# Writing out the batch loops of five stages of a two-layer kernel

### Which function is being tuned?

```python
xn = layernorm(x)
x = x + attention(xn) + experts0(xn)       # 16 heads of 8; shared expert + top 3 of 15 experts
xn = layernorm(x)
x = x + state_space(xn) + experts1(xn)     # 16 states; gated shared expert + top 1 of 16 experts

# attention
qkv = xn @ W_qkv + b_qkv
out = softmax(q @ k.T) @ v

# experts0
shared = gelu(xn @ sW1 + sb1) @ sW2 + sb2
weights = softmax(xn @ gW + gb)            # the top 3 are routed

# state space
h = layernorm(xn) * norm_w + norm_b
xs, res = split(h @ in_proj_w)
xs = silu(conv4(xs))
xp = xs @ x_proj_w                         # 128 columns for the step size, 16 for B, 16 for C
delta = softplus(dr @ dt_proj_w + dt_proj_b)
y = (scan(xs, delta, A, B, C) + xs * D) * silu(res)
out = y @ out_proj_w + xn
```

### What was edited?

In five stages (projection, first routing with the shared expert, residual, second routing with the gated shared expert, step sizes) each hardware loop over pairs of batches becomes a Python loop, so that every pass is emitted with constants. All 17 edits have this form, on SyncE, GpSimd, VectorE, ScalarE and TensorE; the bodies stay.

```diff
 norm_and_project
-            with sp.Fori(1, B // 2 - 1) as i:
+            for i in range(1, B // 2 - 1):
-            with pool.Fori(0, B // 2) as i:
+            for i in range(0, B // 2):
-            with dve.Fori(2, B // 2) as i:
+            for i in range(2, B // 2):
                 for u in range(2):
                     norm(i * 2 + u, u, i, False)
                     project(i * 2 + u - 1, 1 - u)
-            with act.Fori(1, B // 2 - 1) as i:
+            for i in range(1, B // 2 - 1):
-            with pe.Fori(1, B // 2) as i:
+            for i in range(1, B // 2):
 route, with the gated shared expert
-                with pe.Fori(1, B // 2 - 1) as i:
+                for i in range(1, B // 2 - 1):
 SharedExpert
-        with act.Fori(1, B // 2) as i:
+        for i in range(1, B // 2):
-        with pool.Fori(0, B // 2) as i:
+        for i in range(0, B // 2):
 norm_and_mix
-            with sp.Fori(0, B // 2) as i:
+            for i in range(0, B // 2):
-            with pool.Fori(0, B // 2) as i:
+            for i in range(0, B // 2):
-            with dve.Fori(1, B // 2 - 1) as i:
+            for i in range(1, B // 2 - 1):
-            with pe.Fori(1, B // 2) as i:
+            for i in range(1, B // 2):
-            with act.Fori(1, B // 2) as i:
+            for i in range(1, B // 2):
 step_sizes
-            with act.Fori(1, B // 2) as i:
+            for i in range(1, B // 2):
-            with dve.Fori(1, B // 2) as i:
+            for i in range(1, B // 2):
 SharedGated
-        with act.Fori(3, B) as b:
+        for b in range(3, B):
-        with dve.Fori(2, B // 2) as i:
+        for i in range(2, B // 2):
```

### Where does the old version spend its time?

One profiled execution on the slowest core, in us unless ns is written; L12 is line 12 of the kernel. 1 busy time (PEld: TensorE's weight loads), 2 busy tenths in 40 slices (PEclk: granted clock), 3 DMA queues, 4 the chain that ended last, 5 costly groups with the idle time before them and its releaser, 6 DMA issues. The chain is left out here.

```text
span 1549.3 us, 22395 instructions
## 1 busy us (share of the span) xinstructions
PE 1219.1 (79%) x6563; PEld 657.6 (42%) x6564; DVE 1118.3 (72%) x1812; ACT 908.9 (59%) x1481; POOL 712.2 (46%) x634
## 2 busy tenths in 40 slices
PE   4769868888299988885399759886788887887886
PEld 3435412222099922211154339843444443444443
DVE  6767778888155488860573626568799999999995
ACT  4533157777188777776033214486777777777773
POOL 3221075651000051466110360066779788788883
PEclk9789989999699999999599989999799999999998
DMA  3548013442234321322111512210000000000001
GB/s 117 174 137 270 3 46 91 138 123 66 60 106 135 116 64 48 86 52 61 42 41 58 175 58 75 76 39 28 1 1 1 1 1 1 0 0 0 1 1 55
DMA packets 133760, 98.67 MB, mean 64 GB/s; under 512 B 27503, under 2 KB 119873, under 8 KB 133665
## 3 DMA queue, kind: packets, MB, share of 16 engines
q1 hardware_dynamic: 125473, 80.73, 17.8%
q0 software_dynamic: 8192, 16.79, 3.6%
HBM read 48.76 MB, written 40.24 MB: 57 GB/s over the span
## 5 line engine op out<-in xcount | busy, mean ns | idle before, releaser
L2086 DVE TENSOR_TENSOR_SCAN y_h<-y_p_da,y_dbu 128x512 f32<-128x512 f32 x256 | 297.7, 1206 | 28.7 <-ACT y_p_da L2037 14.3
L662 ACT ACTIVATE pr<-p_r 128x1024 f32<-128x1024 f32 x256 | 259.9, 1023 | 96.3 <-PE p_r L573 93.0
L684 DVE TENSOR_REDUCE nmax_sb<-p_r 128x2 f32<-128x1024 f32 x224 | 263.4, 1218 | 34.9 <-PE p_r L550 32.8
L1951 PE MATMUL y_p_y<-y_hc,ident_sb 128*128 128x512 f32 x512 | 247.6, 606 | 11.8 <-DVE y_yz L2110 11.3
L1881 POOL TENSOR_TENSOR y_dbu<-y_du,y_bs 128x512 f32<-128x512 f32 x192 | 239.6, 1272 | 31.1 <-ACT y_bs L2004 24.9
L2037 ACT ACTIVATE y_p_da<-y_dl,A_neg_sb 128x512 f32<-128x512 f32 x256 | 173.1, 688 | 73.0 <-DVE y_h L2086 70.2
L61 POOL DMA_INDIRECT hold_sb<-a_answers,aslot_sb x96 | 90.9, 947 | 160.2 <-POOLq L992 131.7
L583 PE MATMUL p_o<-pr,va 128*32 128x512 f32 x1024 | 138.1, 612 | 17.5 <-ACT pr L662 9.0
L1871 POOL TENSOR_TENSOR y_hc<-y_h,y_cs 128x512 f32<-128x512 f32 x96 | 126.8, 1342 | 50.9 <-ACT y_cs L2028 49.9
L1951 PEld LDWEIGHTS y_p_y<-y_hc,ident_sb 128*128 128x128 f32 x512 | 96.0, 194 | 91.6 <-issue 71.7
L550 PE MATMUL p_r<-ks_sb,qs_sb 48*128 48x512 bf16 x448 | 88.7, 392 | 34.3 <-ACT pr L662 26.3
(11 more groups left out here) (288 smaller groups left out, 2280.5 us busy)
## 6 DMA issues: line engine op xcount, KB each, us to landing
a_table<-zeros_sb SPq DMA_DIRECT2D x1, 7168.0 KB, 32.6
axs<-a_table SPq DMA_DIRECT2D x28, 256.0 KB, 2.9
a_answers<-ay SPq DMA_DIRECT2D x28, 256.0 KB, 2.2
hold_sb<-in_L_ffn_gate_up_proj SPq DMA_DIRECT2D x1, 4096.0 KB, 14.0
q_parts<-qk_p SPq DMA_DIRECT2D x8, 384.0 KB, 2.6
k_parts<-qk_p SPq DMA_DIRECT2D x8, 384.0 KB, 3.3
qs_sb<-q_parts SPq DMA_DIRECT2D x32, 96.0 KB
ks_sb<-k_parts SPq DMA_DIRECT2D x32, 96.0 KB
```

Of the source, the lines that this page charges most:

```text
L662: nc.scalar.activation(pr[:, w % 2, 2 * x:2 * x + 2], p_r[:, bank("st", 2 * w + x)], ACT.Exp).then_inc(exp_done, 1)
L684: nc.vector.tensor_reduce(nmax[:, t, h:h + HQ + 1:HQ], p_r[:, bank("max", p)], AX.X, ALU.max, negate=True).then_inc(max_done, 1)
L1951: nc.tensor.matmul(p_y[:, c], R["ident"][:], hc[:, n % 4, c], start=n == 0, stop=n == NS - 1).then_inc(y_sum, 1)
L2086: nc.vector.tensor_tensor_scan(h[:, n % 4, c], p_da[:, c], dbu[:, n % 2, c], 0.0, ALU.mult, ALU.add).then_inc(h_done, 1)
```

### How long did it take before?

| | |
|---|---|
| median of 3 runs | 1550.97 us (1550.91 to 1555.17) |
| the profiled execution | 1551.02 us, span 1549.3 us |
| granted TensorE clock, mean | 0.929 |
| instructions | 22395 |
| TensorE matmul busy | 1219.1 us (79%) |
| VectorE busy | 1118.3 us (72%) |
| ScalarE busy | 908.9 us (59%) |
| GpSimd busy | 712.2 us (46%) |
| instruction queues q8 and q14 | 45 packets of 0.74 MB in all, 50 of 0.41 MB |

### What was expected?

The prediction took VectorE to set the pace in projection and step sizes, TensorE in the residual stage. Savings of 0.3 and 0.9 us summed to 1.2 us; with possible phase shifts it predicted 1549.8 us, between 1545.5 and 1554.

### What happened to the run time?

New time over old: 0.9964, so close to no change.

With the loops written out the kernel took 1547.44 us (median of 8 runs, 1544.92 to 1548.68) against 1551.20 us of the kernel before (8 runs): a ratio of 0.9964, 95% interval 0.9955 to 0.9973. By the medians that is 3.8 us less, three times the 1.2 us of the forecast's sum. The profiled execution took 1548.68 us, its span is 1546.9 us, 2.4 us less than before.

A forecast was written before the change was run, and what follows sets the result against it.

The forecast's parts named there:

- the forecast's sum: Direct savings of the written-out loops: 0.3 us in the projection and 0.9 us in the step sizes, 1.2 us in all.
- a shift of phases: Longer instruction stream slightly shifts phases; with step-size copies of 0.28 or 2.27 us, this can move more than the loops cost.
- the state space keeps its code: Change acts in five stages only; attention, expert tiles and state space keep their code, and no saving was counted there.
- Projection, 0.3 us from the first batch of each pass: Projection, VectorE: the loop costs 0.16 us once in each of two passes, 0.3 us to be saved.
- The 0.16 us that the forecast read: Projection, wait for the inverse root: 1.19 us in batch 3 outside the loop, 1.35 us in batch 4, first inside.
- the jump costs nothing there: Residual stage, TensorE: logits come 11.02 us apart inside a pass, 11.01 us across its jump; no saving counted.
- Step sizes, 0.9 us: Step sizes, VectorE: six batches in the loop were to save 0.9 us by the pause before a copy.
- The pause of 0.15 us: Step sizes, VectorE: a copy starts 0.15 us after the end of the one before it.
- the slow form of the copy: Step sizes, VectorE: the copy took 0.28 us in one batch and 2.27 us in another.
- Shared-expert loops: Both shared-expert loops wait for TensorE, so the forecast counted no saving for them.
- The way to a slower kernel: VectorE, arriving earlier, meets the slow copy in three more places: 3 x 2.0 us less 1.2 us, about 1555.8 us.

### Why was the prediction right and where it failed?

The forecast was 1549.8 us, most likely no difference over 0.3%; the measured time, 1547.44 us, lies in its range of 1545.5 to 1554 us. By the medians the kernel became 0.24% faster, by the ratio 0.36% (interval 0.27 to 0.45%), so the outcome lies at the edge between the one that the forecast took for the likeliest, within 0.3% (0.69), and a gain of over 0.3% (0.18). The range held because it was wide, with room for a shift of phases; what made most of the gain isn't in the forecast.

**The main cause was ruled out in the first sentence.** The forecast began with the statement that the state space keeps its code. It does, but the code moved: with other instructions ahead of it, ScalarE's state-space loop stands 61 instructions further on in its stream and VectorE's 44. In the kernel before, ScalarE's jump back at the end of the first pass held its next instruction up for 2.46 us, and VectorE idled 2.45 us; in the changed kernel ScalarE's jump takes 0.26 us and VectorE's 2.96 us instead, which costs VectorE 0.99 us only: its sequencer jumped at 1307.75 us, while VectorE itself was still at work on the pass that ended, until 1310.1 us. From ScalarE's jump to VectorE's 21st scan of the next batch it is 39.06 us before and 36.25 us after: 2.8 us, in two traces whose spans differ by 2.4 us and two medians that differ by 3.8 us. Of these, 1.5 us are VectorE's shorter wait (2.45 less 0.99), the other 1.3 us go with TensorE's clock, which went to its half level for 3.4 us behind the slow jump and stayed full behind the fast one: VectorE waited 1.04 us for a product of TensorE there and took 0.22 us longer for the next pair of instructions. In all eight traces it is 219.7 to 220.7 us from ScalarE's jump to VectorE's last scan where the jump was slow (four kernels) and 215.9 to 216.9 us where it was fast (four).

The experiments show it from both sides. Moving ScalarE's loop by 61 instructions in the kernel before, with no loop written out, gave 0.9970 of its time; moving it by 20, which left the jump slow, 0.9996. In the changed kernel, moving ScalarE's loop until its jump was slow again brought the ratio from 0.9964 to 0.9986. VectorE's jump matters little: in the kernel before with ScalarE's jump made fast, the ratio was 0.9970 whether VectorE's took 0.31 or 2.86 us, and making it fast in the changed kernel gave 0.9954, within the intervals of 0.9964. A half-clock stretch followed 5.7 to 10.0 us behind ScalarE's jump in all four traced kernels where it was slow, and in one of the four where it was fast.

**What makes a jump slow** fits the way instructions arrive. Queue 14 brought them in packets of 8,192 bytes (0.42 MB in 52 in the changed kernel). In all seven slow jumps of the eight traces one set out while the jump waited, 0.92 to 0.93 us after ScalarE's jump or 1.05 to 1.16 us after VectorE's; behind the nine quick jumps, of 0.24 to 0.34 us, none did within 2 us. ScalarE's loop has 338 instructions, VectorE's 351. Take it that a packet holds 128, that the first recorded instruction of ScalarE is number 67 of its packet and that of VectorE number 65. Counted so, a loop that lies across three packets jumps back in 0.24 to 0.34 us and one that lies across four in 2.44 to 2.96 us, in all 16 jumps (9 of the one kind, 7 of the other). The two places were chosen to fit, and any from 29 to 69 and from 65 to 87 sort the jumps alike. The jumps and the packets behind them are measured; that the packet's edge is the reason is argued from this agreement, and from the moves by 20 and by 61 instructions that were chosen by it.

The Trainium skill, Runtime: NRT & Kernel Launch, Instruction fetch mechanics, says that a taken branch whose target isn't in the pages at hand has to wait for a fetch of it, and that 16 KiB hold 256 instructions, by which 8 KB hold 128, an estimate. The slow jumps and the packets that set out behind them agree with the wait for a fetch; the blocks that the section gives are of 16 KiB, and the packets of this queue were of 8,192 bytes.

**The sum of the direct savings, 1.2 us, came out about right by luck: its terms were off both ways.** With the jumps of the state-space loop held as before, the kernel with all its batch loops written out took 1.9 us less (0.5 to 3.3 us).
- Projection, 0.3 us from the first batch of each pass: it was 0.83 us. Five batch periods took 44.24 to 44.26 us in the four kernels traced with these loops and 43.41 to 43.44 us in the four without. The 0.16 us that the forecast read came twice in these five periods, as it said, and went: with the loop, VectorE's sequencer computed one more wait behind the end of the wait for the root. What the forecast missed is 0.1 us in every batch (8.79 and 8.94 us become 8.68 us), in a subtraction of VectorE: 2.01 us with the loops, 1.91 to 1.92 us without. It took 2.01 us also in batches that VectorE's own program has written out in both kernels, so VectorE's register work alone isn't the reason, which stays open. The next stage starts at 88.7 to 89.1 us in the four kernels without the loops and at 89.0 to 90.5 us in the four with them.
- Residual stage, "the jump costs nothing there": true of the jump, but not of the loop. Five periods went from 54.94 to 54.60 us, 0.34 us, alike in all kernels of a kind; the whole stage up to the last logits took 94.7 to 94.9 us with the loops and 93.4 to 94.6 us without. Comparing a period inside a pass with one across its jump can't show what both contain: from a batch's first transposes to its router products, TensorE took 1.41 to 1.45 us in the loop's batches before and 1.33 to 1.34 us in the same batches of the changed kernel, and the wait in between ends with ScalarE's copy.
- Step sizes, 0.9 us: nothing. The seven periods of the stage, taken at VectorE's first copy of each batch, add up to 56.9 us before and 57.1 us after. The pause of 0.15 us did go, to 0.04 us, but the batch waits for other engines and for the slow form of the copy anyway.
- Shared-expert loops, counted as nothing because they wait for TensorE: no gain is seen there. From ScalarE's first copy of a result to its eighth the first of these loops took 77.5 us in the four kernels that keep it and 77.3 to 77.6 us in three of the four without; the fourth, the changed kernel, took 80.4 us, with a stretch of half clock inside.

**The way to a slower kernel**, VectorE meeting the slow copy in three more places, didn't come: no copy of about 0.3 us came to over 0.5 us. Two that were slow already took longer (1.51 and 1.65 us became 2.01 us each); over the seven periods the stage lost 0.2 us.

What stays open: TensorE's clock falls to its half level at some places in one kernel and at others in the next, also far from any jump. The changed kernel has such a stretch from 113.3 to 120.1 us that the kernel before hasn't, and was 3 us later behind it, in the profiled execution. Between like kernels, stages come out some 3 us apart in the traces; how much of that is the clock wasn't isolated.

### What carries over to other kernels?

- Before the price of a loop is added up, look at the idle time marked "issue" at the end of each pass of every long loop, also of those that a change doesn't touch: an edit that changes the number of instructions ahead of a loop moves it in its engine's stream. A loop of some 340 instructions jumped back in 0.26 or in 2.46 us, by its place alone, and 61 instructions put into idle time ahead of it were worth about as much as writing out 17 loops (ratios of 0.9970 and 0.9964, intervals overlapping).
- Jumps back of the short loops (up to 226 instructions here) took 0.15 to 0.35 us per pass and engine, and in the projection each batch took 0.1 us more besides; take the price from the period of whole batches, looped against written out, not from one wait.
- A change that seems to gain in code that it doesn't touch is a sign to compare the traces instruction by instruction and to build the same shift without the change.

### What did the runs show of the hardware?

- The slow jump doesn't cost its own wait alone. Behind it TensorE stood still (2.02 us in the kernel before) and its clock was then at 1.2 GHz for 3.4 us, in two of the experiments for 6.8 us; in the kernel before that took another 1.3 us. Such a stretch came behind all four jumps of ScalarE that took 2.44 to 2.60 us, and behind one of the four that took 0.24 to 0.26 us.
- An instruction that waits for something already met took about 0.1 us of VectorE: 85 of them in a row took 8.3 us at the start of the step sizes, and its idle time there grew from 10.0 to 13.1 us.
- The Trainium skill, Advanced Engine Details and Errata, Control Flow Timing, has a compare-and-branch at about 108 ns. In these traces the state-space loop's next instruction starts 0.24 to 0.34 us after the start of a fast jump, and on ScalarE 0.07 to 0.08 us after one that isn't taken; the Trainium skill's figure lies between the two.
